# Order of TensorE's steps in a slot: two projections ahead of two turns

## The chip, the cores and the metric

The kernel runs on one core of a Trainium2 chip. The metric is the time of one execution in microseconds on the device; the time of before is the median of three runs. The engines are named as in the profile: PE is TensorE (matmuls; PEld its weight loads), DVE is VectorE, ACT is ScalarE, POOL is GpSimd, SP is SyncE, whose queue issues the DMAs (SPq).

## The reference, cut to what matters

Activations are (4 batches, 512 tokens, 128 features). The model is a chain of blocks with a layer norm ahead of each:

```python
x = x + 0.5 * channel_mix(layernorm(x))
x = x + t5_attention(layernorm(x))            # 16 heads, relative bias
x = x + 0.5 * channel_mix(layernorm(x))
x = x + 0.5 * local_layers(layernorm(x))      # 2 layers
x = x + min_gru(layernorm(x))                 # a scan over the tokens
x = x + 0.5 * local_layers(layernorm(x))      # the same 2 layers again
```

One local layer, on which the change works, is

```python
qkv = shift_token(x) @ wqkv                   # 8 heads of 64
q, k = rotary(l2norm(q) * qs), rotary(l2norm(k) * ks)
o = local_attention(q, k, v)                  # windows of 64, each looks at itself and the one before
x = x + o @ wo
h = layernorm(shift_token(x)) @ w1 + b1       # values and gates, 341 each
x = x + (values * gelu(gates)) @ w2 + b2
```

All of it is float32.

## The kernel before, in words

The program is a list of stages, each with a function for every engine: first norm and channel mix, the T5 attention, a second channel mix folded into its end, and, from about 500 us on, the class `LocalLayers`: both passes through the two local layers with the recurrence (`SlotGru`) folded between them. Only the last stage is touched.

`LocalLayers` works on tiles of 128 tokens: 2 passes x 2 layers x 4 batches x 4 tiles = 64 tiles. All engines run through the same 66 *slots*, and each engine has its own order of steps in a slot, written out by hand. In slot s TensorE works on several tiles at once: `project_qk` (L1254) and `project_v` (L1266) for tile s+2 (`ahead`), `turn_qk` (L1286) and `score` (L1297) for s+1 (`after`), `turn` (L1326) and `weigh` (L1337) for s-1 (`last`), and `project_out` (L1359) for s-2 (`early`). A turn is eight 128x128 transposes on TensorE into two banks of PSUM, `LA_PT` and `LA_PT + 1`: `turn` for the normalised probabilities, `turn_qk` for the rotated queries and keys. Both use the same two banks, so each waits until what the other wrote there has been copied out.

Four tiles make a group (one batch in one layer). A group's feed-forward follows its attention in three slots: a *norm* slot with `centre` (L1373) and `vary` (L1378), an *up* slot with six calls of `up` (L1382), and a *down* slot with `down` (L1395); then a slot without any of these, *plain* here. Norm slots are 6, 10, ..., 34 and 39, 43, ..., 63. Slots 25 to 42 also carry the recurrence, whose own first norm (`gru.before`, the variable `first`) stands beside `centre` and `vary` in slots 25, 29, 33 and 37.

Engines wait for each other by counting semaphores; within an engine, steps are in the order of the code. The other engines' steps that meet the change, in their order in a slot:

- ScalarE (L1636 on): `copy_out` (L1599) for `early`, four exponentials (L1590), `square(ahead)` (L1553), `copy_turned(last)` (L1593: the first half of the turned probabilities), `square_centred` (L1605: the square between `centre` and `vary`), four more exponentials, `invert_variance`, `copy_qk(after)` (L1575), `copy_v(ahead)` (L1559), then the gelus.
- VectorE (L1824 on): eight `mask` steps (L1747), `copy_turned(last)` (L1763: the second half), `rotate_cos(ahead)` (L1731), `add_out(early)` (L1769), the recurrence's scan, `invert_sums` (L1757), `rotate_sin`, `finish` (L1795: the feed-forward's last addition), `scale`, `sum_squares`.
- SP (L1198 on): `copy_halves(ahead)` (L1179: waits for `copy_v`), then `shift_z` (L1167: two DMAs that bring the shifted sum of a group, which `centre` multiplies in the next slot).

`weigh` waits until `add_out` has read the output of the tile before from bank `LA_O`, in which `project_out` left it:

```python
if n >= 1:
    pe.wait_ge(self.attended, n)
```

Of the kernel before, what the change touches and what calls it, by code (L numbers as in the profile page):

```python
# [288 lines left out]
class T5Tables:  # L289
# [37 lines left out]
    def pe(self, pe):  # L327
        k, nc = self.k, self.k.nc
        pe.wait_ge(self.rel_loaded, 32)
        pe.wait_ge(*self.ready(2))  # L330
        for j in range(2):
            last = nc.tensor.matmul(k.ps[0:H5, j, :], self.rel, self.onehot[:, j * 512:(j + 1) * 512], start=True, stop=True)
        last.then_inc(self.rows_made, 1)
# [695 lines left out]
class LocalLayers:  # L1029
# [220 lines left out]
    def pe(self, pe):  # L1250
# [3 lines left out]
        def project_qk(n):  # L1254
            l, b, i = self.place(n)
            pe.wait_ge(self.h_made, 32 * (n // NT + 1))
            pe.wait_ge(w.attn_loaded[l], 32)
            if n >= 1:
                pe.wait_ge(self.squared, n)
                pe.wait_ge(self.cos_made, n)  # L1260
                pe.wait_ge(self.sin_made, n)
            tokens = self.hs[:, b, i * P:(i + 1) * P]
            nc.tensor.matmul(ps[:, LA_QK, :], tokens, w.wqkv[:, l, 0, :], start=True, stop=True)  # L1263
            nc.tensor.matmul(ps[:, LA_QK + 1, :], tokens, w.wqkv[:, l, 1, :], start=True, stop=True).then_inc(self.qk_made, 1)  # L1264

        def project_v(n):  # L1266
            l, b, i = self.place(n)
            if n >= 1:
                pe.wait_ge(self.v_read, n)
            g = self.group_in(self.slot_of(n) - 2, 2)  # L1270
            if g is not None:
                pe.wait_ge(self.layer_done, g + 1)
            nc.tensor.matmul(ps[:, LA_V, :], self.hs[:, b, i * P:(i + 1) * P], w.wqkv[:, l, 2, :], start=True, stop=True).then_inc(self.v_made, 1)  # L1273

        def wait_gru_read(slot):
            b = self.gru_in(slot, 2)
            if b is not None:
                self.gru.wait_projected_read(pe, b)
            b = self.gru_in(slot, 4)
            if b is not None:  # L1280
                pe.wait_ge(*self.gru.middle.is_ready(b))
            b = self.gru_in(slot, 5)
            if b is not None:
                pe.wait_ge(*self.gru.after.is_ready(b))

        def turn_qk(n):  # L1286
            pe.wait_ge(self.normed, n + 1)
            if n >= 2:
                pe.wait_ge(self.pt_first, self.last_to(self.slot_of(n) - 2) + 1)
                pe.wait_ge(self.pt_second, self.last_to(self.slot_of(n) - 2) + 1)  # L1290
            wait_gru_read(self.slot_of(n) - 2)
            for j in range(self.HEADS // 2):
                pair = self.rot[:, 2 * j:2 * j + 2, :].rearrange("p a d -> p (a d)")
                last = nc.tensor.transpose(ps[:, LA_PT + j // 4, j % 4 * P:(j % 4 + 1) * P], pair, k.ident)  # L1294
            last.then_inc(self.turned_qk, 1)
# [30 lines left out]
        def turn(n):  # L1326
            pe.wait_ge(self.p_normed, n + 1)
            pe.wait_ge(self.qk_read, self.last_to(self.slot_of(n) + 1) + 1)
            wait_gru_read(self.slot_of(n))
            for g in range(2):  # L1330
                if n >= 1:
                    pe.wait_ge(self.pt_second if g else self.pt_first, n)
                for j in range(4):
                    last = nc.tensor.transpose(ps[:, LA_PT + g, j * P:(j + 1) * P], self.e[:, n % 2, 4 * g + j, :], k.ident)  # L1334
                last.then_inc(self.turned, 1)
# [23 lines left out]
        def project_out(n):  # L1359
            pe.wait_ge(self.ot_made, n + 1)  # L1360
            for j in range(INNER // P):
                last = nc.tensor.matmul(O[:, 0:P], w.wo[:, self.place(n)[0], j, :], self.ot[:, j, :], start=(j == 0), stop=(j == INNER // P - 1))  # L1362
            last.then_inc(self.o_made, 1)

        def wait_scores_read(slot):
            pe.wait_ge(self.biased, H8 * (self.last_to(slot) + 1))

        def wait_turned_read(slot):
            pe.wait_ge(self.qk_read, self.last_to(slot + 1) + 1)
            pe.wait_ge(self.pt_first, self.last_to(slot - 1) + 1)  # L1370
            pe.wait_ge(self.pt_second, self.last_to(slot - 1) + 1)

        def centre(g, slot):  # L1373
            pe.wait_ge(self.zs_made, 32 * (g + 1))
            wait_scores_read(slot)
            nc.tensor.matmul(ps[:, LA_S, :], k.centre, self.zs[:, g % B, :], start=True, stop=True).then_inc(self.centred, 1)

        def vary(g):  # L1378
            pe.wait_ge(self.fsquared, g + 1)
            nc.tensor.matmul(ps[:, LA_S + 1, :], k.average, self.fsq, start=True, stop=True).then_inc(self.varied, 1)  # L1380

        def up(g, slot, c, a):  # L1382
            if a == 1 and c == 0:
                pe.wait_ge(self.scaled, g + 1)
                wait_scores_read(slot)
            if a == 1 and c == 2:
                pe.wait_ge(self.v_read, self.last_to(slot + 2) + 1)
                if g >= 1:
                    pe.wait_ge(self.layer_done, g)
            if a == 0:  # L1390
                pe.wait_ge(self.gelued, HB * g + c + 1)
            nc.tensor.matmul(ps[:, self.UP[c], :], w.w1[:, g // B % DEPTH, a, c * P:(c + 1) * P], self.hn,  # L1392
                             start=True, stop=True).then_inc(self.gate_made if a else self.value_made, 1)

        def down(g):  # L1395
            pe.wait_ge(self.gated, HB * (g + 1))
            for c in range(HB):
                last = nc.tensor.matmul(ps[:, LA_V, :], w.w2[:, g // B % DEPTH, c, :], self.hidden[:, c, :],  # L1398
                                        start=(c == 0), stop=(c == HB - 1))
            last.then_inc(self.down_made, 1)  # L1400
# [14 lines left out]
        for slot in range(self.SLOTS):  # L1415
            ahead, after, last, early = (self.tile_in(slot + d) for d in (2, 1, -1, -2))
            norm, ups, downs = (self.group_in(slot, s) for s in range(3))
            first, project, middle, final = (self.gru_in(slot, s) for s in (1, 2, 4, 5))
            if ahead is not None:
                project_qk(ahead)  # L1420
            if last is not None:
                turn(last)
            if norm is not None:
                centre(norm, slot)
            if first is not None:
                wait_scores_read(slot)
                self.gru.before.centre(pe, first)
            if early is not None:
                project_out(early)
            if early == NT - 1:  # L1430
                w.offsets(pe)
            if norm is not None:
                vary(norm)
            if first is not None:
                self.gru.before.vary(pe, first)
            if after is not None:
                turn_qk(after)
            if downs is not None:
                down(downs)
            elif ahead is not None:  # L1440
                project_v(ahead)
            if ups is not None:
                for c in range(HB):
                    up(ups, slot, c, 1)
            if last is not None:
                weigh(last)
            if downs is not None and ahead is not None:
                project_v(ahead)
            if ups is not None:
                for c in range(HB):  # L1450
                    up(ups, slot, c, 0)
            if project is not None:
                wait_turned_read(slot)
                self.gru.project(pe, project)
            if middle is not None:
                wait_turned_read(slot)
                self.gru.middle.centre(pe, middle)
            if final is not None:
                wait_turned_read(slot)
                self.gru.after.centre(pe, final)  # L1460
            if after is not None:
                score(after)
            if middle is not None:
                self.gru.middle.vary(pe, middle)
            if final is not None:
                self.gru.after.vary(pe, final)
# [623 lines left out]
```

## Time and profile before

| | us |
|---|---|
| time before, median of 3 runs (1229.59 to 1234.54) | 1231.98 |
| the profiled execution's own time | 1233.94 |
| its span, first to last instruction | 1232.1 |
| TensorE busy in the span | 1146.5 (93%) |
| VectorE busy | 906.7 (74%) |
| ScalarE busy | 888.2 (72%) |
| GpSimd busy | 607.1 (49%) |

The profile is of one execution. In the order of time each line is one instruction, or a run of like ones (the count behind x), with its start, its length and, in brackets, how long its engine was idle before it and what ended that. The ends of matmuls are modelled, so starts are the surer reading there. A line number stands for a step: the names above carry them.

### The profile page before, as it was taken

To read this page: it belongs to the slowest core of one execution; us is meant where nothing else is said; L and a number is where in the kernel's file an instruction comes from. 1 tells how busy PE (TensorE), PEld (TensorE's weight loads), DVE (VectorE), ACT (ScalarE), POOL (GpSimd) and SP (SyncE) were. 2 spreads that over 40 slices of the span, in tenths; PEclk is the share of its full clock that TensorE was granted. 3 is DMA by queue.
4 is the path that set the end of the run, shared out by engine and by line. 5 is a ranking of instruction groups with operands and counts; after the bars stand their busy time and mean duration, and the time that the engine had idled before them with its cause. 6 is when DMAs were issued, how large, how long until landed. Compare 5 with 4: busy or idle time off the path is not lost.

```text
span 1232.1 us, 39942 instructions
## 1 busy us (share of the span) xinstructions
PE 1146.5 (93%) x15750; PEld 694.5 (56%) x15750; DVE 906.7 (74%) x2423; ACT 888.2 (72%) x2392; POOL 607.1 (49%) x396
## 2 busy tenths in 40 slices
PE   4899999999999988799999999989998999999997
PEld 1345655555555553376666666555455566666664
DVE  2498878887878875787777777757677677777773
ACT  4676656666656657688878888867878679778874
POOL 0266655655646652465555554442534446554640
PEclk9999999999999999899999999999999999999999
DMA  5622222222322222311111211010111112111110
GB/s 159 248 58 80 56 66 67 63 71 54 80 55 60 74 54 71 107 32 32 40 40 23 44 40 31 19 31 18 39 23 27 36 31 49 41 31 28 40 40 18
DMA packets 35641, 66.97 MB, mean 54 GB/s; under 512 B 6736, under 2 KB 8208, under 8 KB 35456
## 3 DMA queue, kind: packets, MB, share of 16 engines
q1 hardware_dynamic: 35456, 64.43, 19.9%
q8 instruction: 126, 2.06, 0.7%
q14 instruction: 59, 0.48, 0.1%
HBM read 15.32 MB, written 1.11 MB: 13 GB/s over the span
## 4 chain that ended last, share of the span: by engine, by line
PE 78%; ACT 6%; issue 5%; DVE 5%; DMA 3%; SPq 2%; POOL 1%; DVEq 0%; ACTq 0%; POOLq 0%
PE ps L483 11%; PE ps L462 9%; PE ps L1392 6%; PE ps L1355 5%; PE ps L1322 5%; PE ps L1294 5%; PE ps L1273 4%; PE ps L1263 4%; PE ps L1362 4%; PE ps L1334 3%; PE ps L1264 3%; PE ps L1398 3%; DMA arena<-arena 2%; PE ps L491 2%; PE ps L448 2%
## 5 line engine op out<-in xcount | busy, mean ns | idle before, releaser
L415 POOL TENSOR_TENSOR arena<-arena 128x1024 f32<-128x1024 f32 x128 | 241.2, 1893 | 178.0 <-DVE arena L657 177.9
L568 ACT ACTIVATE arena<-arena 128x512 f32<-128x512 f32 x256 | 182.5, 714 | 138.4 <-DVE arena L643 138.3
L1221 POOL TENSOR_TENSOR arena<-arena 128x1024 f32<-128x1024 f32 x64 | 121.4, 1896 | 227.2 <-DVE arena L1761 227.2
L1590 ACT ACTIVATE arena<-arena 128x128 f32<-128x128 f32 x512 | 198.2, 390 | 27.9 <-DVE arena L1753 27.3
L643 DVE CUSTOM_DVE_ANT_0 arena<-ps,arena 128x512 f32<-128x512 f32 x256 | 164.5, 688 | 48.5 <-PE ps L462 45.8
L1753 DVE CUSTOM_DVE_ANT_0 arena<-ps,near,arena 128x128 f32<-128x128 f32 x512 | 144.7, 347 | 40.0 <-PE ps L1322 40.0
L483 PEld LDWEIGHTS ps<-arena 32*64 32x64 f32 x8192 | 120.8, 130 | 74.0 <-issue 47.6
L653 DVE STREAM_TRANSPOSE arena<-arena 128x1024 f32<-128x1024 f32 x128 | 156.7, 1232 | 2.3 <-POOL arena L415 2.0
L483 PE MATMUL ps<-arena 32*64 32x128 f32 x8192 | 139.3, 274 | 18.8 <-issue 14.8
L1228 POOL TENSOR_TENSOR arena<-arena 128x1024 f32<-128x1024 f32 x64 | 151.0, 2360 | 0.0
L462 PE MATMUL ps<-arena 64*128 64x512 f32 x512 | 144.7, 648 | 2.5 <-DVE arena L643 0.8
L1590 ACT ACTIVATION_READ_ACCUMULATOR arena<-arena 128x1 f32 x512 | 97.0, 190 | 0.0
L1234 POOL TENSOR_TENSOR arena<-arena 128x512 f32<-128x512 f32 x64 | 67.9, 1060 | 53.2 <-ACT arena L1573 47.2
L1355 PEld LDWEIGHTS ps<-arena 128*64 128x64 f32 x2048 | 64.9, 138 | 47.3 <-issue 47.3
L1392 PE MATMUL ps<-arena 128*128 128x512 f32 x180 | 84.4, 604 | 0.8 <-DVE arena L1753 0.6
L1739 DVE TENSOR_TENSOR arena<-ps,arena 128x1024 f32<-128x1024 f32 x64 | 77.9, 1217 | 7.0 <-ACT arena L1557 6.3
L1334 PEld LDWEIGHTS ps<-consts,arena 128*128 128x128 f32 x512 | 59.2, 140 | 40.8 <-issue 40.8
L1729 DVE TENSOR_REDUCE arena<-arena 128x16 f32<-128x1024 f32 x64 | 77.4, 1209 | 0.0
L1294 PE MATMUL ps<-consts,arena 128*128 128x128 f32 x512 | 68.2, 277 | 9.2 <-ACT arena L1597 3.1
L1564 ACT ACTIVATE arena<-ps 128x512 f32<-128x512 f32 x64 | 37.7, 588 | 53.6 <-PE ps L1273 53.6
L1745 DVE TENSOR_TENSOR arena<-ps,arena 128x1024 f32<-128x1024 f32 x64 | 75.2, 1175 | 0.0
L1322 PEld LDWEIGHTS ps<-arena 64*64 64x64 f32 x2048 | 56.3, 134 | 32.6 <-issue 27.2
(175 smaller groups left out, 2105.2 us busy)
## 6 DMA issues: line engine op xcount, KB each, us to landing
arena<-arena SPq DMA_DIRECT2D x191, 128.0 KB, 2.4
arena<-arena SPq DMA_DIRECT2D x64, 192.0 KB, 2.6
arena<-rel_rows SPq DMA_DIRECT2D x16, 448.0 KB, 9.0
arena<-arena SPq DMA_DIRECT2D x64, 64.0 KB, 2.1
arena<-y SPq DMA_DIRECT2D x32, 128.0 KB, 2.3
arena<-arena SPq DMA_DIRECT2D x15, 127.8 KB, 2.4
arena<-in_wqkv SPq DMA_DIRECT2D x2, 768.0 KB, 5.1
x<-in_x SPq DMA_DIRECT2D x4, 256.0 KB, 5.2
```

Of the source, the lines that this page charges most:

```text
L415: nc.gpsimd.tensor_tensor(e, e, scale, ALU.mult).then_inc(self.normed, 1)
L462: nc.tensor.matmul(ps[:, T5_S + i, :], self.q[rows, u % 2, qt * P:(qt + 1) * P], self.kk[rows, u % 2, :], start=True, stop=True).then_inc( ...
L483: last = nc.tensor.matmul(ps[cols, T5_W + a, 0:P], self.v[rows, u % 3, (a - c) % self.GROUPS, c // self.GROUPS, cols], self.pt[rows, u % 2 ...
L568: nc.scalar.activation(self.e[:, r % 3, i, :], self.neg[:, i, :], ACT.Exp, bias=self.nmax[:, i:i + 1], scale=-1.0, accum_out=self.sums[:, ...
L643: nc.vector.tensor_tensor_reduce(out=self.neg[:, i, :], in0=ps[:, T5_S + i, :], in1=self.bias_all[:, 2 * (u % PAIRS) + h, at:at + T], scal ...
L653: nc.vector.transpose(self.pt[:, u % 2 * 2:u % 2 * 2 + 2, qt, :], self.e[:, r % 3, 2 * s:2 * s + 2, :]).then_inc(self.turned, 1)
L1228: nc.gpsimd.tensor_tensor(flat(self.rot), flat(self.cosp), flat(self.sinp), ALU.add).then_inc(self.rotated, 1)
L1294: last = nc.tensor.transpose(ps[:, LA_PT + j // 4, j % 4 * P:(j % 4 + 1) * P], pair, k.ident)
L1355: last = nc.tensor.matmul(O[j * DK:(j + 1) * DK, hp * P + half * WIN:hp * P + (half + 1) * WIN], self.v[:, 2 * i + half, h * DK:(h + 1) * ...
L1392: nc.tensor.matmul(ps[:, self.UP[c], :], w.w1[:, g // B % DEPTH, a, c * P:(c + 1) * P], self.hn, start=True, stop=True).then_inc(self.gate ...
L1590: nc.scalar.activation(self.e[:, s, h, :], self.neg[:, h, :], ACT.Exp, bias=self.nmax[:, h:h + 1], scale=-1.0, accum_out=self.sums[:, s, h ...
L1753: nc.vector.tensor_tensor_reduce(out=self.neg[:, h, :], in0=ps[:, LA_S + h % 2, h // 2 * P:(h // 2 + 1) * P], in1=k.near[:, min(n % NT, 1) ...
```

## The change

Inside TensorE's part of a slot two pairs of steps change places: `project_out(early)` now stands ahead of `centre` and of `turn(last)`, where `turn(last)` was the first of them; and `down` or `project_v(ahead)` now stands ahead of `turn_qk(after)`. The order in a slot was `project_qk`, `turn`, `centre`, `project_out`, `vary`, `turn_qk`, `down` or `project_v`; it becomes `project_qk`, `project_out`, `centre`, `turn`, `vary`, `down` or `project_v`, `turn_qk`. Everything behind is as before, and no other engine's program is touched.

```diff
             if ahead is not None:
                 project_qk(ahead)
-            if last is not None:
-                turn(last)
+            if early is not None:
+                project_out(early)
             if norm is not None:
                 centre(norm, slot)
             if first is not None:
                 wait_scores_read(slot)
                 self.gru.before.centre(pe, first)
-            if early is not None:
-                project_out(early)
+            if last is not None:
+                turn(last)
             if early == NT - 1:
                 w.offsets(pe)
             if norm is not None:
                 vary(norm)
             if first is not None:
                 self.gru.before.vary(pe, first)
-            if after is not None:
-                turn_qk(after)
             if downs is not None:
                 down(downs)
             elif ahead is not None:
                 project_v(ahead)
+            if after is not None:
+                turn_qk(after)
             if ups is not None:
```

## Rows read from the trace of the kernel before

**Rows 1.** The page's chain that ended last: share of the span by engine.

```profile
PE 78%; ACT 6%; issue 5%; DVE 5%; DMA 3%; SPq 2%; POOL 1%; DVEq 0%; ACTq 0%; POOLq 0%
```

**Rows 2.** Windows: length, busy us (instructions) of PE, PEld, DVE, ACT, POOL; clock, DMA.

```profile
527.00:756.00 229.00, 227.98 (x2288) 149.94 (x2284) 173.64 (x536) 188.92 (x568) 127.31 (x93) 1.00 0.16 35
756.00:983.00 227.00, 207.22 (x1784) 124.48 (x1784) 160.86 (x440) 174.13 (x479) 94.31 (x68) 0.98 0.13 28
```

**Rows 3.** Order of time, TensorE, slot 9 (plain): start, length, engine, line, shape.

```profile
596.43 1.04 PE L1334 MATMUL ps<-consts,arena 128*128 128x128 f32 x8
597.30 1.06 PE L1362 MATMUL ps<-arena 128*128 128x128 f32 x8
598.34 1.06 PE L1294 MATMUL ps<-consts,arena 128*128 128x128 f32 x8
599.25 1.02 PE L1273 MATMUL ps<-arena 128*128 128x512 f32 x2
600.20 1.15 PE L1355 MATMUL ps<-arena 128*64 128x64 f32 x32
601.28 1.10 PE L1322 MATMUL ps<-arena 64*64 64x128 f32 x32
```

**Rows 4.** Order of time, VectorE and ScalarE, the same slot.

```profile
597.50 0.69 DVE L1767 COPY arena<-ps 128x512 f32<-128x512 f32 x1 [0.49 <-PE ps L1334]
...
599.24 0.28 DVE L1779 TENSOR_TENSOR arena<-ps,y 128x128 f32<-128x128 f32 x1
...
599.62 1.01 ACT L1582 ACTIVATE arena<-ps 128x1024 f32<-128x1024 f32 x1
```

**Rows 5.** Order of time, TensorE and ScalarE, slot 14 (norm).

```profile
644.93 1.04 PE L1334 MATMUL ps<-consts,arena 128*128 128x128 f32 x8
...
645.81 1.12 PE L1376 MATMUL ps<-arena,consts 128*128 128x512 f32 x2
...
646.14 0.57 ACT L1597 ACTIVATE arena<-ps 128x512 f32<-128x512 f32 x1
...
646.77 1.05 PE L1362 MATMUL ps<-arena 128*128 128x128 f32 x8
...
646.97 0.60 ACT L1607 ACTIVATE arena<-ps 128x512 f32<-128x512 f32 x1 [0.25 <-PE ps L1376]
647.46 0.39 ACT L1590 ACTIVATE arena<-arena 128x128 f32<-128x128 f32 x1
...
647.66 1.09 PE L1380 MATMUL ps<-arena,consts 128*128 128x512 f32 x2
```

**Rows 6.** Order of time, SP's second issue of shift_z and the centre that needs it.

```profile
602.60 0.59 SPq L1177 DMA_DIRECT2D arena<-arena  x1
...
605.01 1.12 PE L1376 MATMUL ps<-arena,consts 128*128 128x512 f32 x2
```

**Rows 7.** The chain in order of time: one such transfer, start and length.

```profile
684.96 2.38 DMA arena<-arena
```

**Rows 8.** Waits on TensorE, 510 to 1212: us in total, times, longest us.

```profile
PE ps L1334 <- DVE y L949: 3.9, 4, 2.3
...
PE ps L1294 <- ACT arena L1597: 3.1, 6, 0.8
PE ps L1273 <- DVE y L1799: 2.8, 3, 1.0
...
PE ps L1334 <- DVE arena L951: 1.9, 3, 0.7
```

**Rows 9.** Order of time: copy of queries and keys, and the scores waiting for it.

```profile
508.26 1.02 ACT L1582 ACTIVATE arena<-ps 128x1024 f32<-128x1024 f32 x1 [1.67 <-DVE arena L1816]
...
509.34 0.92 PE L1322 MATMUL ps<-arena 64*64 64x128 f32 x12 [1.35 <-ACT arena L1582]
```

**Rows 10.** Windows around two holes of TensorE; the clock is the third figure from the end.

```profile
822.00:825.00 3.00, 3.00 (x13) 2.12 (x11) 0.80 (x3) 1.85 (x8) 0.00 (x0) 0.63 0.39 87
...
1190.00:1194.00 4.00, 2.36 (x16) 1.64 (x15) 2.62 (x17) 2.78 (x12) 3.16 (x2) 1.00 0.76 222
```

## The prediction

> **What bounds the kernel now.** I read the chain that ended last first: TensorE carries 78% of it [rows 1]. The table of windows then splits the third stage, where the change sits: in its first 229 us TensorE is busy for 227.98 us, in the 227 us with the gated recurrence for 207.22 us [rows 2]. So most of the stage is one dense queue on TensorE, and a step that only changes places there is worth nothing; what counts is a step that has to wait in its new place. For that I read the order of time of one slot of each kind, by *starts*: from one start to the next is what a step really takes.
>
> In a slot with nothing but a tile's own steps ("plain") these are: turn of probabilities 0.87 us, output's projection 1.04, turn of queries and keys 0.91, values' projection 0.95, weighing 1.08, then scores [rows 3]. The output's projection takes only 0.89 where another step follows it [rows 5]. The other 0.15 is a wait: VectorE copies the turned probabilities from 597.50 to 598.19 and the next turn, which overwrites their bank, starts at 598.34 [rows 3, 4]. From the start of one turn to that of the next is therefore at least 1.91 us, and a hand-off from VectorE costs 0.15; from TensorE's last transpose to VectorE's start it is 0.20.
>
> The row of that turn shows no idle time before it [rows 3]. The Trainium skill (Perfetto Trace Analysis, Per-engine timelines) says why: TensorE's ends are estimated from an instruction's size, not observed. By idle times alone the term for down slots below would be 0 and the sum 1.5 us higher; the starts decide here.
>
> **The change, part by part.** No instruction is added or removed, none of the moved steps issues a DMA, and ScalarE's, VectorE's, GpSimd's and SP's programs stay as they are. Each of these queues runs in its own order, though, and the turn of probabilities, on which two of them wait, now comes one step later.
>
> *(a) Norm slots (the feed-forward's layer norm).* Today: turn 644.93, centre 645.81, output's projection 646.77, vary 647.66 [rows 5]. Vary needs the square of the centred values. ScalarE's queue has the copy of the turned probabilities *ahead* of that square; today that copy runs at 646.14, beside centre, and the square ends at 647.57, 0.09 before vary. Afterwards: projection 644.93, centre 645.82, turn 646.78. The copy can start when the first four of eight transposes are done (0.44) plus 0.20: 647.42. The square starts 0.48 later, since ScalarE's starts overlap (the exponential behind today's square starts 0.49 after it), at 647.90, ends at 648.50, and vary starts at 648.59. Without the wait it would be 646.78 + 0.88 = 647.66. Wait: 0.93 us. Bounds: 0.64 if nothing is lost between the engines (0.44 + 0.48 + 0.60 - 0.88), 1.45 if ScalarE has to see all eight transposes and overlaps nothing. I take 0.93, the sum of measured pieces. Queued behind vary on TensorE are the values' projection, the second turn, weighing and scores, all 0.93 later; ScalarE spends the time on the next four exponentials, so its inversion of the variance behind them is not pushed by the whole wait.
>
> *(b) Copy of queries and keys.* Scores need ScalarE's copy of what the second turn wrote. That copy starts 0.91 + 0.20 after the turn's start, and scores 1.08 after the copy's start [rows 9]: 2.19 us from turn to scores. Today the values' projection and weighing stand between (2.86 in the plain slot), afterwards weighing alone: 0.91 + 1.08 = 1.99. In a norm slot this costs 0.20. Bounds 0 and 0.4.
>
> *(c) Plain slots.* The turn starts at 597.31 instead of 596.43 (+0.88). The turn of queries and keys may start 1.91 later, 599.22, and weighing at 600.13. But weighing waits until VectorE has added the previous tile's output out of the same bank, and on VectorE that addition stands behind the copy of the turned probabilities and a rotation. It ran at 599.24 to 599.52 [rows 4] and now runs 0.88 later, to 600.40; with 0.15 weighing starts at 600.55 instead of 600.20: +0.35. The copy of (b) starts at 600.33 and allows scores at 601.41; weighing ends at 601.63, so (b) is hidden. What is hidden today becomes the last wait: the addition's cover was the values' projection. Bounds 0 (rotation not late) and 0.7.
>
> *(d) DMA of the shifted sum.* The norm slot behind a plain one multiplies what two DMAs bring. SP issues them behind the copies of values, which wait for ScalarE's copy of values, which stands behind the copy of queries and keys. That one starts at 600.33 instead of 599.62 [rows 4]: +0.70, so SP's issue too. Its second issue was at 602.60, such a transfer takes 2.38, and centre started at 605.01, with 0.03 to spare [rows 6, 7]. The slot begins 0.35 later, the data 0.70: centre waits 0.35. Bounds 0 and 0.7.
>
> *(e) Up slots.* Turn of queries and keys to scores is covered by nine more matmuls' work. The third gate matmul may wait some 0.1 for the copy of values, and the 0.15 of today's early turn is gone: 0, bounds -0.15 and +0.25. *Down slots.* Down now stands between the two turns, so the 0.15 goes: -0.15; weighing and the values' projection (2.03) behind the turn of queries and keys, with its own 0.91, cover (b).
>
> *(f) The stretch with the recurrence.* Waits that end there [rows 8]: the second turn for ScalarE's copy, 3.1 us in six slots; the values' projection now stands in that hole, so I give back 3.1. The first turn for a norm's result, 3.9 + 1.9 in seven slots; output's projection fills part, but where a norm follows ScalarE is the late one and (a) takes it back: -2 of 5.8. In three slots the values' projection waits 2.8 for VectorE, which reaches the feed-forward's last addition only behind the scan and behind the copy of the turned probabilities: +0.88 each, +2.6. Together -2.5; bounds -8 and +4.
>
> Sum, by the schedule of 66 slots: 11 norm slots outside the stretch x (0.93 + 0.20) = 12.4; ten of them behind a plain slot x 0.35 = 3.5; 12 plain x 0.35 = 4.2; 10 down x -0.15 = -1.5; the first slot with the recurrence's own norm, which has the same order, and the norm slot after it 2 x 1.13 = 2.3; (f) -2.5. Total +18.4 us. The profiled execution took 1233.94 us (span 1232.1 and 1.84 around it): 1252.3. That execution lies 1.96 above the median of the runs, 1231.98; against the median the forecast is **1250.4 us**, its own range 1240 to 1262 (a at 0.64 to 1.45 in 13 slots is -3.8 to +6.8, f another 6 each way).
>
> **Rivals.**
> *R1, only the order changes.* If (a) and (c) don't bite because ScalarE's and VectorE's slack absorbs 0.88 us, the time is 1232. For: TensorE is 99.6% busy in the first window. Against: 0.09 and 0.03 us of slack where I looked [rows 5 to 7]. Chance 0.07.
> *R2, faster.* The early turn stops waiting: 0.15 in 32 plain, up and down slots (4.8), plus all of the 3.1 and 5.8 of (f): 13.7 less, 1218.3. Its place is the bank of the turned probabilities, and it decides if the square in (a) and the addition in (c) come early enough by more than 0.9 and 0.35. For: the six waits are real. Against: the plain slot's gap between turns stays 1.91, since the values' projection is no longer than the output's. Chance 0.06.
> *R3, the clock falls.* In 822 to 825, behind a hole of 2.3 us, the granted clock was 0.63, a mix of the levels 2.4 and 1.2 GHz; over a wait on DMA in 1190 to 1194, with TensorE busy for 2.36 of 4 us, it stayed 1.00 [rows 8, 10]. Three us at 0.63 lose 3 x 0.37 = 1.1. If each of 13 new holes did that, +14 on the forecast: 1265. It decides if holes of about 1 us are enough; none in these rows was. Chance 0.09. The Trainium skill (TensorE: Matmul & The Clock Gate, The HAM clock gate) has the throttled state as the default that only activity lifts; by that rule alone every new hole counts against the engine, as in R3; the stretch at 1190 speaks against so strict a reading.
>
> **How the numbers follow.** Forecast 0.78, R1 0.07, R2 0.06, R3 0.09. A measurement of this kernel tells about 0.5% (6 us) from no change. Faster: R2, 0.06. Same: R1, 0.07. Slower: the rest, 0.87. The range 1238 to 1264 leaves out R2, R1 and what of R3 lies above it.
>
> **What would show it.** In norm slots TensorE idle before vary (L1380) about 0.9 us, released by ScalarE's square (L1607), and the copy (L1597) ahead of it starting 0.6 after the turn; in plain slots weighing (L1355) released by VectorE's addition (L1779); fewer waits of L1294 on L1597; centre (L1376) waiting on DMA in most norm slots. I am wrong in (a) if vary starts straight after the turn, and in the whole if that first window is not about 10 us longer.

## The result, and the profile after

The changed kernel takes **1261.33 us** (median of 4 runs, 1259.86 to 1266.23); the kernel before, beside it on the same chip, 1233.26 (4 runs, 1229.59 to 1234.66). The ratio is 1.024, 95% interval 1.0217 to 1.0263: slower. The forecast was 1250.4 in a range of 1238 to 1264. The profiled execution took 1266.23 us (span 1264.4), the longest of the four, 32.3 us more span than the one before.

First the order of time of a plain slot (9) and of the norm slot behind it in the changed kernel; columns as in [rows 3 to 5].

```profile
600.03 1.05 PE L1362 MATMUL ps<-arena 128*128 128x128 f32 x8
600.92 1.04 PE L1334 MATMUL ps<-consts,arena 128*128 128x128 f32 x8
601.80 1.02 PE L1273 MATMUL ps<-arena 128*128 128x512 f32 x2
602.00 0.69 DVE L1767 COPY arena<-ps 128x512 f32<-128x512 f32 x1 [1.39 <-PE ps L1334]
602.83 1.06 PE L1294 MATMUL ps<-consts,arena 128*128 128x128 f32 x8
603.74 0.28 DVE L1779 TENSOR_TENSOR arena<-ps,y 128x128 f32<-128x128 f32 x1
604.12 1.15 PE L1355 MATMUL ps<-arena 128*64 128x64 f32 x32 [0.22 <-issue]
605.20 1.10 PE L1322 MATMUL ps<-arena 64*64 64x128 f32 x32
...
609.04 1.12 PE L1376 MATMUL ps<-arena,consts 128*128 128x512 f32 x2
610.00 1.04 PE L1334 MATMUL ps<-consts,arena 128*128 128x128 f32 x8
610.64 0.60 ACT L1597 ACTIVATE arena<-ps 128x512 f32<-128x512 f32 x1 [1.02 <-PE ps L1334]
611.13 0.59 ACT L1607 ACTIVATE arena<-ps 128x512 f32<-128x512 f32 x1
611.77 1.12 PE L1380 MATMUL ps<-arena,consts 128*128 128x512 f32 x2 [0.74 <-ACT arena L1607]
```

In the norm slot the copy of the turned probabilities (L1597) starts 0.64 us after the turn, the square (L1607) 0.49 behind it, and vary (L1380) 1.77 after the turn, where it needs 0.88: 0.89 us lost. In the plain slot VectorE's addition (L1779) ends at 604.02, and weighing (L1355) starts 0.10 later, 1.29 after the second turn, where 0.99 is enough (below, in the run with the square and the output's addition first). The profile puts that wait down to "issue"; in three of the stage's first slots it names the addition. The second turn still starts 1.91 us after the first.

The waits on TensorE from 510 to 1245 us (us in total, times, longest) answer to [rows 8].

```profile
PE ps L1380 <- ACT arena L1607: 10.7, 15, 0.7
PE ps L1273 <- DVE y L1799: 6.5, 4, 2.1
PE ps L1376 <- DMA arena<-arena: 6.4, 6, 2.2
PE ps L1376 <- DVE arena L1753: 5.1, 3, 2.4
PE ps L934 <- ACT arena L938: 2.9, 4, 0.7
...
PE ps L1294 <- ACT arena L1597: 0.7, 2, 0.3
```

Vary's wait for the square has become the largest. The second turn's wait for ScalarE fell from 3.1 to 0.7 us, and the first turn's waits for a norm (3.9 and 1.9) are off the list; in their place centre waits 5.1 for VectorE's masks (L1753; 0.7 before), and the recurrence's own vary (L934) 2.9 for its square.

Weighing stands in every slot from 1 to 65 but 33, and the difference of two such starts is what a slot takes, all waits and the clock in it. Worked out so from one profiled execution each, for all kernels told of here, in us. The last column is what the clock took of the three stretches: the length of each window times one minus the clock granted in it.

| kernel | slot 9 plain | 10 norm | 11 up | 12 down | slots 3 to 24 | 25 to 42 | 43 to 65 | of them the clock |
|---|---|---|---|---|---|---|---|---|
| before | 8.76 | 9.42 | 10.27 | 12.35 | 221.69 | 226.14 | 230.71 | 0, 3.4, 0 |
| changed | 9.08 | 10.44 | 10.56 | 12.17 | 234.03 | 236.08 | 242.43 | 3.4, 6.8, 1.7 |
| first exchange alone | 9.65 | 10.34 | 11.17 | 13.24 | 242.25 | 235.12 | 250.34 | 1.7, 3.4, 0 |
| second exchange alone | 8.59 | 9.83 | 10.36 | 12.17 | 224.82 | 222.22 | 231.82 | 3.4, 0, 0 |
| changed, square first | 9.08 | 9.52 | 10.84 | 12.16 | 228.56 | 226.47 | 237.69 | 0, 1.7, 1.7 |
| changed, last addition first | 9.08 | 10.52 | 10.57 | 12.17 | 233.17 | 228.50 | 242.31 | 1.7, 3.4, 1.7 |
| changed, square and addition first | 8.78 | 9.83 | 10.68 | 12.16 | 226.19 | 229.27 | 235.88 | 0, 5.1, 1.7 |
| changed, DMAs first | 9.08 | 10.25 | 10.57 | 12.16 | 228.15 | 237.05 | 236.57 | 0, 8.5, 0 |
| changed, all four | 8.79 | 9.43 | 10.68 | 12.17 | 222.95 | 222.91 | 231.20 | 0, 3.4, 0 |
| before, two covers | 8.76 | 9.31 | 10.28 | 12.34 | 220.33 | 227.47 | 228.00 | 0, 3.4, 0 |
| hybrid | 8.76 | 9.31 | 10.28 | 12.17 | 219.49 | 221.51 | 227.59 | 0, 1.7, 0 |

The change costs 12.3 us in slots 3 to 24, 9.9 in the stretch with the recurrence (25 to 42), for which the forecast was -0.2 (2.3 for its first two norms, -2.5 for the rest), and 11.7 behind it: 34.0 in all, of which the last column gives 8.5 to the clock (11.9 against 3.4). What happened in the stretch with the recurrence, slot 28, in order of time:

```profile
812.90 1.15 PE L1355 MATMUL ps<-arena 128*64 128x64 f32 x32
815.26 0.74 DVE L1799 SCALAR_TENSOR_TENSOR y<-ps,vec,arena 128x512 f32<-128x512 f32 x1
816.15 2.05 PE L1273 MATMUL ps<-arena 128*128 128x512 f32 x2 [2.09 <-DVE y L1799]
817.99 1.72 PE L930 MATMUL ps<-arena,consts 128*128 128x512 f32 x2
```

And the window from 816 to 820 (columns as in [rows 2]; the clock is the third figure from the end):

```profile
816.00:820.00 4.00, 3.85 (x16) 1.54 (x20) 1.87 (x3) 0.85 (x2) 2.24 (x3) 0.58 0.03 7
```

The values' projection waits 2.09 us for the feed-forward's last addition (L1799), and behind the hole TensorE runs at a granted clock of 0.58, a mix of its levels of 2.4 and 1.2 GHz: the same two matmuls take 2.05 us instead of 1.02.

A norm slot in which the DMAs are late (14), SP's second issue and the centre that needs it, answers to [rows 6]:

```profile
648.88 1.81 SPq L1177 DMA_DIRECT2D arena<-arena  x1
...
652.51 1.12 PE L1376 MATMUL ps<-arena,consts 128*128 128x512 f32 x2 [1.15 <-DMA arena<-arena]
```

The issue itself took 1.81 us here instead of 0.59.

### The profile page after: what moved, and what is told of

Its sections match the earlier page's. It is cut to its first block, busy times and chain, and to the rows that moved or that the text cites. A ratio compares the mean times of both kernels' runs of the same rounds, so it can differ in the third digit from the quotient of the medians.

```text
span 1264.4 us, 39942 instructions
## 1 busy us (share of the span) xinstructions
PE 1157.5 (92%) x15750; PEld 699.9 (55%) x15750; DVE 901.6 (71%) x2423; ACT 896.6 (71%) x2392; POOL 607.9 (48%) x396
## 4 chain that ended last, share of the span: by engine, by line
PE 72%; ACT 9%; issue 7%; DVE 4%; DMA 3%; SPq 2%; POOL 1%; DVEq 0%; ACTq 0%; POOLq 0%
PE ps L483 11%; PE ps L462 9%; PE ps L1392 6%; PE ps L1322 4%; PE ps L1273 4%; PE ps L1355 4%; PE ps L1294 4%; PE ps L1334 4%; PE ps L1263 3%; PE ps L1362 3%; DMA arena<-arena 3%; PE ps L1264 3%; PE ps L1398 2%; PE ps L491 2%; ACT arena L1590 2%
## 5 line engine op out<-in xcount | busy, mean ns | idle before, releaser
L1753 DVE CUSTOM_DVE_ANT_0 arena<-ps,near,arena 128x128 f32<-128x128 f32 x512 | 144.5, 346 | 49.4 <-PE ps L1322 49.0
L1767 DVE COPY arena<-ps 128x512 f32<-128x512 f32 x64 | 44.3, 692 | 108.6 <-PE ps L1334 108.6
L1582 ACT ACTIVATE arena<-ps 128x1024 f32<-128x1024 f32 x64 | 65.5, 1024 | 41.5 <-PE ps L1294 39.8
L1362 PEld LDWEIGHTS ps<-arena 128*128 128x128 f32 x512 | 67.2, 193 | 35.1 <-issue 28.1
L1355 PEld LDWEIGHTS ps<-arena 128*64 128x64 f32 x2048 | 66.0, 139 | 23.9 <-issue 23.9
L1739 DVE TENSOR_TENSOR arena<-ps,arena 128x1024 f32<-128x1024 f32 x64 | 77.8, 1215 | 1.6 <-ACT arena L1557 1.5
L1322 PE MATMUL ps<-arena 64*64 64x128 f32 x2048 | 73.1, 282 | 4.7 <-ACT arena L1582 3.4
```

The source lines that it names most:

```text
L1322: last = nc.tensor.matmul(ps[queries, LA_S + j, hp * P:(hp + 1) * P], self.qk[rows, hp, at + half * WIN:at + (half + 1) * WIN], keys, star ...
L1753: nc.vector.tensor_tensor_reduce(out=self.neg[:, h, :], in0=ps[:, LA_S + h % 2, h // 2 * P:(h // 2 + 1) * P], in1=k.near[:, min(n % NT, 1) ...
```

## The experiments

**The first exchange alone.** The second turn goes back ahead of down and of the values' projection.

```diff
+            if after is not None:
+                turn_qk(after)
             if downs is not None:
                 down(downs)
             elif ahead is not None:
                 project_v(ahead)
-            if after is not None:
-                turn_qk(after)
```

> Only the first exchange: the output's projection ahead of the first turn; the second turn stays ahead of down and of the values' projection. Theory (waits behind steps that come too early): the 0.93 us at vary in 11 + 2 norm slots stays, 12 us, and outside the norm slots nothing now stands between the two turns, which cannot start less than 1.91 us apart: some 32 plain, up and down slots outside the recurrence lose 0.88 us each, 28 us, the stretch with the recurrence about 8 more. 1233 + 12 + 28 + 8 = 1281 us, range 1268 to 1294; in plain slots the second turn starts 1.9 us after the first, with some 1.0 us idle before it. Rival A (each exchange carries its own share of the loss): half of the 28 us, 1247. Rival B (the second exchange is the costly one): only the norm slots' 12 us, 1245.

Measured: 1280.47 us (1278.99 to 1282.58), ratio 1.0392 (1.0364 to 1.042). The waits on TensorE over the stage, the first two of the list:

```profile
PE ps L1294 <- DVE arena L1767: 30.6, 35, 0.9
PE ps L1380 <- ACT arena L1607: 10.3, 14, 0.7
```

Then a plain slot's two turns:

```profile
600.89 1.04 PE L1334 MATMUL ps<-consts,arena 128*128 128x128 f32 x8
602.80 1.06 PE L1294 MATMUL ps<-consts,arena 128*128 128x128 f32 x8 [0.88 <-DVE arena L1767]
```

The turns keep their 1.91 us, which is now idle time: 35 times 0.88. The table shows +0.89 in plain, up and down slots alike. Rivals A and B are out: the first exchange makes the loss, some 49 us, and the second, added to it, takes some 20 of them back.

**The second exchange alone.** The first turn goes back to the front.

```diff
+            if last is not None:
+                turn(last)
-            if early is not None:
-                project_out(early)
             ...
-            if last is not None:
-                turn(last)
+            if early is not None:
+                project_out(early)
```

> Only the second exchange: down and the values' projection ahead of the second turn; the first turn stays first in the slot. Theory: the wait at vary and the one for VectorE's addition are gone, since the first turn is as early as before. Left are the copy of queries and keys 0.63 us later (scores +0.05 in 12 plain slots, +0.2 in 11 norm slots, 2.8 us), what SP issues behind it (centre waits up to 0.55 us in ten norm slots, in half of them by the changed kernel's trace, 2.8 us), and -0.17 in ten down slots (-1.7). 1233 + 2.8 + 2.8 - 1.7 = 1237 us, range 1231 to 1243. Rival A (each exchange its own share): 1247. Rival B (the second is the costly one): 1249, the whole loss without the norm slots' 12 us.

Measured: 1232.03 us (12 runs, 1228.98 to 1235.54), ratio 1.0004 (0.9988 to 1.0021): no change, at the low end of the range. Plain and down slots gain 0.17, up slots lose 0.09 and norm slots 0.41; four of them together +0.15. The sum had plain slots at +0.05, and centre's waits for DMAs at 2.8 us more; these came to 4.6 us against 3.6 before, 1.0 more. The stretch with the recurrence is 3.9 us shorter in the table, but 3.4 of that is the clock, which fell twice in it in the profile of the kernel before and not in this one; this one lost as much in slots 5 and 6.

**The square ahead of the copy.** In the changed kernel, on ScalarE:

```diff
-            if last is not None:
-                copy_turned(last)
             if norm is not None:
                 square_centred(norm)
             if first is not None:
                 self.gru.before.square(act, first)
+            if last is not None:
+                copy_turned(last)
```

> The changed kernel, with ScalarE's square of the centred values ahead of its copy of the turned probabilities. Theory (a): vary waits only because that copy stands ahead of the square. The 15 waits of together 10.7 us go, and nothing takes their place: 1261 - 11 = 1250 us, range 1246 to 1254; vary starts 0.88 us after the turn. Rival A (the wait only moves, to the second turn or to weighing, which need the copy that is now second): over 1257. Rival B (holes make the clock fall, so that each hole less gives back more than itself): under 1246, and a granted clock above 0.986.

Measured: 1247.49 us (1245.82 to 1252.53), ratio 1.013 (1.0103 to 1.0157). A norm slot of it:

```profile
605.09 1.12 PE L1376 MATMUL ps<-arena,consts 128*128 128x512 f32 x2
606.05 1.04 PE L1334 MATMUL ps<-consts,arena 128*128 128x128 f32 x8
606.25 0.60 ACT L1607 ACTIVATE arena<-ps 128x512 f32<-128x512 f32 x1 [0.56 <-PE ps L1376]
606.75 0.59 ACT L1597 ACTIVATE arena<-ps 128x512 f32<-128x512 f32 x1
606.92 1.10 PE L1380 MATMUL ps<-arena,consts 128*128 128x512 f32 x2
...
611.15 1.10 PE L1322 MATMUL ps<-arena 64*64 64x128 f32 x32 [0.31 <-DVE arena L1784]
```

Vary starts 0.87 us after the turn and has no wait left; the copy, now second, starts 0.70 after the turn instead of 0.64. Term (a) is shown. Of the 0.9 us, 0.3 is given back in 11 slots: scores wait for VectorE to scale the norm (L1784), so the up interval grows by another 0.28. By the table half of the gain lies in the stretch with the recurrence (236.08 to 226.47), where the recurrence's own vary (L934) has the same cause: its four waits of 2.9 us are one of 0.7. But 5.1 of these 9.6 us are the clock, and 3.4 of the 5.5 in slots 3 to 24: of 19.8 us by the table 8.5 are the clock's and 11.3 are left, which is what the theory gave for the waits. Rival A is out. Rival B holds in part for this profile; the median lies above its bound of 1246.

**The feed-forward's last addition ahead of the scan.** In the changed kernel, on VectorE, in slots that have both:

```diff
             if middle is not None:
+                if downs is not None:
+                    finish(downs, 0)
                 self.gru.scan(dve, middle)
...
-            if downs is not None:
-                finish(downs)
+            if downs is not None:
+                finish(downs, 1 if middle is not None else None)
```

Here `finish(g, 0)` makes only the sum for y, and `finish(g, 1)` only the addition to x.

> The changed kernel, with VectorE's last addition of the feed-forward ahead of the recurrence's scan in the slots that have both (the second half of that addition, for x, stays behind). Theory: in four slots the values' projection waits for this addition, 6.5 us together, because the late first turn delays the copy, the rotation and so the scan that stand ahead of it. With the addition ahead of the scan these waits go, and the granted clock does not fall behind three of them (some 3 us more): 1261 - 6.5 - 3 = 1252 us, range 1248 to 1257. Rival A (the scan, 0.65 us later, is what bounds these slots through the recurrence's second norm): 1259 to 1263, with the idle time moved to L930 or to the masks. Rival B (the holes go, the clock falls all the same): 1255.

Measured: 1254.16 us (5 runs, 1250.17 to 1258.23), ratio 1.0179 (1.0153 to 1.0205). Slot 28 (L1800 is the addition, L1020 the scan):

```profile
809.78 0.75 DVE L1800 SCALAR_TENSOR_TENSOR y<-ps,vec,arena 128x512 f32<-128x512 f32 x1 [0.56 <-PE ps L1398]
...
811.63 1.12 PE L1273 MATMUL ps<-arena 128*128 128x512 f32 x2
813.26 1.10 PE L930 MATMUL ps<-arena,consts 128*128 128x512 f32 x2 [0.51 <-DVE arena L1020]
```

The hole of 2.09 us is one of 0.51, for the scan: a little of rival A. The stretch is 7.6 us shorter (236.08 to 228.50). The waits for the addition fell from 6.5 to 0.3 us and 1.5 came for the scan, so some 4.7 of it are the holes; 3.4 are the clock, which fell twice in the stretch instead of four times and not where these holes had been. That speaks against rival B in this profile; the times alone do not decide, since its 1255 lies as near as the theory's 1252.

**The square and the output's addition.** The edit of the square, and on VectorE:

```diff
+            if early is not None and early != NT - 1:
+                add_out(early)
             if last is not None:
                 copy_turned(last)
             if ahead is not None:
                 rotate_cos(ahead)
             if early == NT - 1:
                 w.add_offsets(dve)
-            if early is not None:
                 add_out(early)
```

> The changed kernel with two covers put back on other engines: ScalarE's square ahead of its copy of the turned probabilities, as before, and VectorE's addition of the output ahead of its copy of the turned probabilities and the rotation (but for the one slot in which the offsets share the bank). Theory (c): in plain slots weighing waits for this addition because the copy and the rotation stand ahead of it and now start 0.88 us later; the +0.32 us of 12 plain slots and the 1.1 us in the first three go: 1247.5 - 4.5 = 1243 us, range 1240 to 1246. Rival A (weighing has another wait right behind, for the copies of the turned probabilities or the halves of the values): 1247, no change. Rival B (the addition delays the copy behind it, and so the second turn): over 1249.

Measured: 1241.62 us (1236.56 to 1248.28), ratio 1.0082 (1.0051 to 1.0113). A plain slot of it:

```profile
600.45 0.29 DVE L1779 TENSOR_TENSOR arena<-ps,y 128x128 f32<-128x128 f32 x1 [0.52 <-PE ps L1362]
...
601.32 0.69 DVE L1767 COPY arena<-ps 128x512 f32<-128x512 f32 x1 [0.58 <-PE ps L1334]
...
602.16 1.06 PE L1294 MATMUL ps<-consts,arena 128*128 128x128 f32 x8
603.15 1.15 PE L1355 MATMUL ps<-arena 128*64 128x64 f32 x32
```

VectorE has time for the addition before the turn's copy can start, weighing starts 0.99 after the second turn, and the plain slot is 8.78 us, as before (8.76). Term (c) is shown. In the stretch with the recurrence this profile is longer than that with the square alone (229.27 against 226.47); the clock took 3.4 us more of it. Without the clock the three stretches are 4.8 us shorter together, where the theory gave 4.5.

**The DMAs of the shifted sum first.** In the changed kernel, on SP:

```diff
-            if ahead is not None:
-                copy_halves(ahead)
             if norm is not None:
                 shift_z(norm)
+            if ahead is not None:
+                copy_halves(ahead)
```

> The changed kernel, with SP's two DMAs of the shifted sum ahead of the copies of values in its slot. Theory (d): centre waits for these DMAs in six norm slots, 6.4 us, because SP issues them behind copies that wait for ScalarE's copy of values. Issued when the sum is ready they land over 2 us earlier: 1261 - 6 = 1255 us, range 1252 to 1258, no wait of L1376 on a DMA. Rival A (the copies of values, which now come later, are missed by weighing): 1261 or more. Rival B (the lateness lies in the transfers and the issue, one of which took 1.81 instead of 0.60 us, not in the place): over 1258, with waits of 1 to 2 us left in two or three slots.

Measured: 1256.36 us (1250.59 to 1258.08), ratio 1.019 (1.0166 to 1.0215). SP in the plain slot ahead of norm slot 14:

```profile
645.64 0.46 SPq L1176 DMA_DIRECT2D arena<-arena  x1
646.15 0.60 SPq L1177 DMA_DIRECT2D arena<-arena  x1
647.08 0.46 SPq L1186 DMA_DIRECT2D arena<-arena  x1
...
648.23 2.17 SPq L1165 DMA_DIRECT2D arena<-y  x1
```

The issue needed by centre starts 0.4 us after the weighing of that slot (645.72) instead of 2.5 (648.88 against 646.37), and no wait of centre on a DMA is left. A long issue still occurs, 2.17 us, on one for which nothing waits; so the place decided, rival A and most of rival B are out. By the table the slots outside the recurrence gain 11.7 us. Of these 5.1 are the clock, which in the changed kernel's profile fell in slots 5 and 6 and in norm slot 63 (0.77 and 0.80 in the windows 1220 to 1224 and 1224 to 1228), and in this one in neither; the rest, some 6.6, lies in the norm slots, where the kernel before also had its 3.6 us of waits for DMAs.

**All four together.**

> The changed kernel with all four covers: the square and the addition ahead of the copies of the turned probabilities, the feed-forward's last addition ahead of the scan, the DMAs of the shifted sum ahead of the copies of values. Theory: the changed order of TensorE's steps costs nothing by itself, only what the other engines bring late. From the run with the square alone, 1247.5, go 4.5 (addition), 6.2 (DMA) and 3 to 5 (last addition): 1233 us, range 1227 to 1239, level with the kernel before. Rival A (some of the loss is in TensorE's own order or in the copy of queries and keys, which no cover here touches): 1240 or more. Rival B (the covers help more than the loss, since they also take waits of the kernel before away): under 1227.

Measured: 1229.04 us (12 runs, 1226.75 to 1233.37), ratio 0.9985 (0.997 to 1.0001): level with before. A norm slot of it, and the scores behind:

```profile
601.03 1.02 PE L1376 MATMUL ps<-arena,consts 128*128 128x512 f32 x2
601.89 1.04 PE L1334 MATMUL ps<-consts,arena 128*128 128x128 f32 x8
602.76 1.10 PE L1380 MATMUL ps<-arena,consts 128*128 128x512 f32 x2
...
605.53 1.15 PE L1355 MATMUL ps<-arena 128*64 128x64 f32 x32
606.84 1.10 PE L1322 MATMUL ps<-arena 64*64 64x128 f32 x32 [0.15 <-ACT arena L1582]
```

In these slots only the wait of scores for the copy of queries and keys, term (b), is left: 0.15 us in the row, 0.23 by starts (scores 1.31 behind weighing instead of 1.08). Up slots stay 0.41 longer than before and down slots are 0.18 shorter.

**The order of before with two covers** (the last addition first, the DMAs first).

> The order of before throughout, with the two covers that also concern it: the feed-forward's last addition ahead of the scan, the DMAs of the shifted sum ahead of the copies of values. It tells what of the run with all four covers is the covers' own gain and what the changed order still costs. Theory (the covers take 2.8 and 3.6 us of waits from the kernel before too): 1231.5 - 6 = 1225.5 us, range 1222 to 1229; the changed order with all covers (1229.0) is then still some 3.5 us dearer, mostly the 0.4 us of its up slots, and of the hybrid's gain (1223.6) some 2 to 4 us are due to the second exchange where it pays. Rival A (those waits were hidden behind others): 1231; then the changed order costs nothing once it is covered, and the hybrid's whole gain is the exchange's.

Measured: 1228.22 us (12 runs, 1223.97 to 1233.27), ratio 0.9973 (0.9954 to 0.9992). Half of the expectation. The DMAs bring their share: 221.69 to 220.33 and 230.71 to 228.00 in the table. The last addition brings nothing in this order (226.14 to 227.47, with 3.4 us of clock in both); its waits became this one, for the scan:

```profile
PE ps L930 <- DVE arena L1020: 4.1, 3, 1.4
```

So for the second cover rival A holds. Against the run with all four covers the intervals overlap: covered, the changed order is not measurably dearer. By the table it loses 2.6 and 3.2 us outside the recurrence, mostly in the up slots, and gains 4.6 in it.

**A hybrid.** The two covers, and the second exchange only where it paid:

```diff
+            soon = downs is not None or 25 <= slot <= 42
-            if after is not None:
+            if after is not None and not soon:
                 turn_qk(after)
             if downs is not None:
                 down(downs)
             elif ahead is not None:
                 project_v(ahead)
+            if after is not None and soon:
+                turn_qk(after)
```

> The order of before, with the second exchange (down or the values' projection ahead of the second turn) only in down slots and in slots 25 to 42, where it gained in the run of the second exchange alone (0.18 in each of 11 down slots, 3.9 us in the stretch); besides, the feed-forward's last addition ahead of the scan (2.8 us of waits before) and the DMAs of the shifted sum ahead of the copies of values (3.6 us of waits before). Theory: 1231 - 5.9 - 2.8 - 3.6 = 1219 us, range 1214 to 1226, faster than both kernels. Rival A (TensorE is so dense that each wait taken away leaves the next one to end last): 1229 to 1232. Rival B (the scan and the copies of values, pushed back, cost more): over 1232.

Measured: 1223.64 us (6 runs, 1218.82 to 1225.27), ratio 0.9925 (0.9904 to 0.9945), faster than both kernels. It is within its range, and 4.6 us short of the theory; rivals A and B are out. Over the kernel with the two covers alone the table gives 0.8 and 0.4 us outside the recurrence, where the down slots gain 0.17 each and slot 43 loses 0.45, and 6.0 in it, 1.7 of them the clock. The second turn's wait for ScalarE, 3.1 us with the two covers alone, is off the list here, and the one for the scan fell from 4.1 us to this:

```profile
PE ps L930 <- DVE arena L1020: 1.5, 3, 0.5
```

That the choice of the stretch paid was in part luck: of the 3.9 us that the second exchange alone gained there, for which I chose it, 3.4 were the clock.

## Why the prediction was right, and where it was not

The direction and the mechanism were right: the first exchange makes the first turn 0.88 us later, and three engines' queues have work behind it that TensorE needs at once. Four edits on those queues, none on TensorE, bring the time back to 1229, some 3 us of it by waits that the kernel before had too (its own order with two of these edits takes 1228.22).

- *(a)* 0.93 forecast; 0.89 measured in slot 10.
- *(b)* 0.20 forecast; scores in the changed norm slot start 1.19 after weighing (614.56 to 615.75) instead of 1.08: 0.11. (The 2.86 us that its working names for the values' projection and weighing are 2.94 by the starts in [rows 3]; nothing hangs on it.)
- *(c)* 0.35 forecast; 0.32 in the table.
- *(d)* 0.35 in ten slots, 3.5; by the slots, where the plain pattern is +1.02, the excess is 1.2 in slot 14, 0.4 in 22, 1.3 in 55, 1.8 in 63 and below nothing in 18 and 47: 4.3 together. In slot 63, though, the clock took 1.7, so some 2.7 are left, as by the waits themselves (6.4 us against 3.6, the row below). The sum nearly held, the pattern didn't: three slots bear it, the others hardly any.
- *(e)* Down slots -0.15 forecast, -0.18 measured. Up slots 0 forecast, +0.29: 0.11 of it is the scores of (b), and the last 0.16 comes in the gate matmuls, which take 2.82 us until weighing instead of 2.66; what holds them there is not shown. That the 0.15 of the early turn would be gone there was wrong: the turns stay 1.91 apart, with one projection between them.

Centre's waits for DMAs before, beside the 6.4 above:

```profile
PE ps L1376 <- DMA arena<-arena: 3.6, 4, 1.6
```

**The step that failed is (f).** With the two norms it contains, the stretch was to change by -0.2 us; it changed by +9.9, 3.4 of it the clock and 6.5 waits. The table tells how much that is of the miss. The profiled execution, 4.9 us above the median of its kernel, is 34.0 us longer in slots 3 to 65, where the sum had 18.4. Of the 15.6 between them 8.5 are the clock, 6.7 are (f), and outside the stretch nearly nothing is left: without the clock slots 3 to 24 and 43 to 65 lose 8.9 and 10.0 us, and the sum has some 8.8 and 9.9. That this fits so well is in part luck, since two errors offset each other: 11 up slots cost 2.8 us more than forecast, the norm slots some 2 less.

Four parts of (f), by the waits on TensorE from 756 to 983 us in both kernels:
- The "+0.88 each" of the values' projection became 6.2 against 2.8 us in three slots, 1.1 each.
- Of the 5.8 us of the first turn's waits for a norm I gave back 2. They are gone, but centre, now ahead of the turn, waits 5.1 us instead of 0.7 for masks that VectorE runs behind that very norm: -1.4.
- I applied (a) to one of the recurrence's four own norms. L934 waits in all four, 2.9 us.
- I applied (a) to one of the four norm slots in the stretch and left the others to the netting. Vary waits for the square in all four, 3.0 us against 0.8 before, in the order changed, before:

```profile
PE ps L1380 <- ACT arena L1607: 3.0, 4, 0.7
...
PE ps L1380 <- ACT arena L1607: 0.8, 1, 0.8
```

The second turn gave back 2.8 of its 3.1 us, as forecast. Smaller waits changed as well, and the parts do not add up to the last us. The clock comes on top: in the stretch it took 6.8 us in the changed kernel, 3.4 before. That is R3 in part: not behind holes of 0.9 us, as R3 had it, but behind longer ones, the three new ones of 2.03 to 2.10 us for the last addition and one of 2.59 in slot 40, where the output's projection waits for ScalarE's copy (L1603; 1.44 before). It isn't the hole alone: in the run with the square first the same hole in slot 28 is followed by no fall:

```profile
808.69 1.10 PE L1273 MATMUL ps<-arena 128*128 128x512 f32 x2 [2.10 <-DVE y L1799]
```

The window of that time is at full clock:

```profile
808.00:812.00 4.00, 3.31 (x37) 1.84 (x38) 2.67 (x4) 1.69 (x3) 2.24 (x3) 1.00 0.13 27
```

From the weighing of slot 28 to that of slot 29 it takes 2.5 us less than the changed kernel; 0.7 is L934's wait, the rest, 1.8, the clock. Likewise the clock fell behind the 24 one-column matmuls of the offsets (L894) in the profiles of the changed kernel, of either exchange alone and of the last addition first, and not in the other seven; the changed kernel lost 3.4 us there:

```profile
556.00:560.00 4.00, 4.00 (x16) 2.86 (x17) 2.86 (x6) 1.10 (x6) 1.90 (x1) 0.57 0.02 6
```

Which execution meets such a fall is left open. The Trainium skill (TensorE: Matmul & The Clock Gate, The HAM clock gate) has the gate judge activity on a beat of its own, which the program's start does not set; that agrees with these rows, but no run here tests it.

R1 and R2 are out. The 4.8 us that R2 put on the early turn's 0.15 exist in the down slots, and in plain slots only if the first turn stays where it was (8.59 against 8.76 with the second exchange alone).

## What to carry to other kernels

Before a step is moved back on a dense engine, list for each other engine what stands in its queue behind the work that this step releases, and who waits for that; here 0.9 us of delay cost up to 0.9, 0.3 and 1.3 us a slot behind three queues, and moving four entries there took it back to within the noise. Exchanges that look like one change can have opposite signs: one alone cost 49 us, the other alone nothing, and on top of the first it took some 20 back; where each pays differs by the kind of slot. A stretch with its own chain of dependences needs its own slot by slot count; netting its waits by hand missed 6.7 us. And before two profiles are compared stretch by stretch, take off what the clock took of each: here that was up to 8.5 us of a stretch, more than most of the terms sought.

## What was not expected of the hardware

Issuing one and the same DMA on SP took 0.59 us in most slots and 1.81 ahead of norm slot 14 of the changed kernel; in other runs it was long in the same slot, in another or in none (1.91 at most). What holds it was not found. A wait with a clear cause can stand under "issue": weighing's 0.22 us in nine plain slots went away with VectorE's addition.
